# Linear attention: spreading the denominators' reciprocals by transfers through device memory

## The edit

For all passes but the last, SyncE stores the reciprocals (128 partitions x 512) in device memory as soon as they are made, waits for that store, and reads them back in four transfers, each of which copies four rows to 64 partitions: two transfers fill pairs 0 to 3, two fill pairs 4 to 7. They land in the buffer that later takes the remainders (`QS[1]`), so they also wait until the output products of the pass before have read it. VectorE scales from there and no longer from PSUM. ScalarE's rounding of the reciprocals, VectorE's splitting of them and the spreading products are left in the end of the last pass alone. The key-value products with Wo (`kw`) wait for their own PSUM bank's earlier reader in place of the scaling.

```diff
+        rdb = QS[1][:].bitcast(F32)
...
     def pe_part(pe, b, n):
...
                 if first(b):
                     continue
-                if u in SPREAD_AFTER:
-                    pe_spread(pe, b - 1, SPREAD_AFTER.index(u))
                 for i in OUT_AFTER.get(u, ()):
                     pe_out(pe, b - 1, i)
...
                 elif not first(b):
-                    pe.wait_ge(qs_ready, NP_ * b - 1 + i)
+                    pe.wait_ge(kw_lo, NKW * b - 1 + i)
...
     def act_part(act, b, n):
...
-                if j == 0 and not first(b):
-                    act_rd(act, b - 1)
...
     def dve_scale(dve, e, p):
 
-            dve.wait_ge(spread_psum, NP_ * e + p + 1)
+            if e < B - 1:
+                dve.wait_ge(rd_spread[p // 4], 16 * 2 * (e + 1))
+                by = rdb[:, p, :]
+            else:
+                dve.wait_ge(spread_psum, p + 1)
+                by = ps[:, DB + p % 2, :]
             if p >= NQR:
                 dve.wait_ge(qs_lo, NP_ * e + p - NQR + 1)
-            nc.vector.tensor_tensor(qs[:, p % NQR, :], ps[:, DB + p % 2, :], qf[:, p, :], ALU.mult).then_inc(qs_ready, 1)
+            nc.vector.tensor_tensor(qs[:, p % NQR, :], by, qf[:, p, :], ALU.mult).then_inc(qs_ready, 1)
...
     def dve_part(dve, b, n):
             for j in range(NJ):
-                if j == 1 and not first(b):
-                    dve_rdt(dve, b - 1)
...
+        def sync_spread(sp, e):
+
+            sp.wait_ge(rd_ready, e + 1)
+            sp.dma_start(rd_d[e % 2], rd).then_inc(rd_stored, 16)
+            if not first(e):
+                sp.wait_ge(y_psum, NJ * e)
+            sp.wait_ge(rd_stored, 16 * (e + 1))
+            heads = rd_d[e % 2].rearrange("(c r) t -> r c t", r=CT)
+            for g in range(2):
+                for a in range(2):
+                    r = 2 * g + a
+                    sp.dma_start(rdb[LD * a:LD * a + LD, 4 * g:4 * g + 4, :],
+                                 heads[r:r + 1].broadcast_to([LD, 4, S])).then_inc(rd_spread[g], 16)
...
     def sync_part(sp, b, n):
...
+            if not first(b):
+                sync_spread(sp, b - 1)
             sync_unit(sp, 4 * b)
             sync_unit(sp, 4 * b + 1)
...
+    rd_d = nc.dram_tensor("rd_scratch", (2, P, S), F32).ap()
```

More of the change, by code:

```diff
@@ L808, in _, with linear_attention @@
             program(dve, dve_part)
-def linear_attention(nc, x, wo, bo, sel_d, g2, gate, w1, w2, w3, route, y2_d, xf_d, w_d, out, ident, pblk, qs,
+def linear_attention(nc, rd_d, x, wo, bo, sel_d, g2, gate, w1, w2, w3, route, y2_d, xf_d, w_d, out, ident, pblk, qs,
                      plan, y2_stored, z_stored, r1_stored, xf_stored, wh_stored, wl_stored, ahead, linear, w_at, rows_end):
@@ L956, in linear_attention @@
         spread_psum = sem("spread_psum")
+        rd_stored = sem("rd_stored")
+        rd_spread = [sem(f"rd_spread{g}") for g in range(2)]
         qs_ready = sem("qs_ready")
@@ L994, in linear_attention @@
         NRD, NRA = 8 + NP_ + KT, 8
-        SPREAD_AFTER = range(5, 5 + NP_)
         OUT_AFTER = {15: (0, 1)}
@@ L1047, in pe_spread @@
             if p == 0:
-                pe.wait_ge(rdt_ready, e + 1)
+                pe.wait_ge(rdt_ready, 1)
             if p < 2:
@@ L1173, in pe_totals @@
             pe.wait_ge(sel_ready, 1)
-            pe.wait_ge(qs_ready, NP_ * (B - 1))
+            pe.wait_ge(kw_lo, NKW * (B - 1))
             nc.tensor.matmul(ps[:, DB, 0:P], SELT, ONES, start=True, stop=True).then_inc(tot_psum, 1)
@@ L1610, in dve_rdt @@
         def dve_rdt(dve, e):
-            dve.wait_ge(rd_hi, e + 1)
+            dve.wait_ge(rd_hi, 1)
             nc.vector.scalar_tensor_tensor(out=rdT[:], in0=rh.bitcast(F32), scalar=lowm[:, 0:1], in1=rd,
@@ L2110, in build @@
                           (qs[:].rearrange("p a n -> p (a n)"), t['L0_attn_Wk'], pblk, ahead_loaded, wqk_d, t['L0_attn_Wv']), linear)
-        W, w_end = linear_attention(nc, t['L0_attn_x'], t['L0_attn_Wo'], t['L0_attn_bo'], t['sel'],
+        W, w_end = linear_attention(nc, rd_d, t['L0_attn_x'], t['L0_attn_Wo'], t['L0_attn_bo'], t['sel'],
                          t['L0_ffn_g2'], t['L0_ffn_gate'], t['L0_ffn_w1'], t['L0_ffn_w2'], t['L0_ffn_w3'], t['route'],
```

## The computation

```python
qf = relu(q @ proj) + 1e-6              # per head: 512 tokens x 64 features
kf = relu(k @ proj) + 1e-6
kv = einsum('bhnf,bhnd->bhfd', kf, v)
den = einsum('bhnf,bhf->bhn', qf, kf.sum(axis=-2)) + 1e-6
num = einsum('bhnf,bhfd->bhnd', qf, kv)
out = (num / den[..., None])            # heads joined: 512 x 1024
out = out @ Wo + bo
```

## Baseline

| | before |
|---|---|
| time, median of 3 runs | 1580.85 us (1578.67 to 1584.03) |
| the profiled execution, its time | 1581.42 us |
| its span | 1579.6 us |
| PE busy | 1444.9 us (91%) |
| VectorE (DVE) busy | 923.5 us (58%) |
| ScalarE (ACT) busy | 616.1 us (39%) |
| GpSimd (POOL) busy | 431.1 us (27%) |
| moved by DMA | 145.30 MB, mean 92 GB/s |

### Profiler output for the unedited kernel

How to read it: one execution, slowest core, us unless ns; L and a number is a source line. 1 busy time by engine, 2 the same in 40 slices (tenths; PEclk the granted TensorE clock), 3 DMA queues, 4 the chain that set the end, 5 groups by cost and what they waited for, 6 DMA issues and landing times. The chain is left out here.

```text
span 1579.6 us, 27491 instructions
## 1 busy us (share of the span) xinstructions
PE 1444.9 (91%) x9864; PEld 1154.1 (73%) x9864; DVE 923.5 (58%) x2445; ACT 616.1 (39%) x1266; POOL 431.1 (27%) x336
## 2 busy tenths in 40 slices
PE   4789999999998699899998999876999999999997
PEld 4566666676654478687786887765888888888886
DVE  5787777778751666667666766783333333333332
ACT  5135554554566133333334223111333333333332
POOL 2310011011001324425245333112333333333332
PEclk8989999999999799999999999978999999999999
DMA  4935435523730533534434412305722222222222
GB/s 138 232 56 109 87 56 102 107 59 67 156 115 14 173 125 107 157 94 137 140 94 137 111 64 60 117 31 183 245 41 34 42 34 41 35 41 35 41 35 28
DMA packets 97282, 145.30 MB, mean 92 GB/s; under 512 B 12048, under 2 KB 63376, under 8 KB 95872
## 3 DMA queue, kind: packets, MB, share of 16 engines
q1 hardware_dynamic: 77328, 109.71, 26.2%
q0 software_dynamic: 19824, 33.83, 11.2%
HBM read 83.56 MB, written 59.38 MB: 90 GB/s over the span
## 5 line engine op out<-in xcount | busy, mean ns | idle before, releaser
L1923 PE MATMUL ps<-W,xT 128*128 x1206 | 318.9, 400 | 1.1 <-DMA W<-w_scratch 1.1
L575 ACT ACTIVATE prob<-ps 128x512 f32<-128x512 f32 x320 | 188.5, 601 | 169.9 <-PE ps L497 166.5
L2019 DVE TENSOR_TENSOR h<-sl,ps 128x256 f32<-128x256 f32 x201 | 84.8, 422 | 277.1 <-ACT sl L1989 277.1
L1923 PEld LDWEIGHTS ps<-W,xT 128*128 128x128 f32 x1206 | 214.4, 190 | 36.4 <-issue 1.5
L1898 POOL DMA_INDIRECT out<-yo,qs x67 | 106.3, 1587 | 300.0 <-ACT yo L2001 280.5
L463 PE MATMUL ps<-kp,qs 128*128 128x512 f32 (+3 forms) x512 | 171.2, 384 | 9.0 <-DVE maxs L665 7.4
L1989 ACT ACTIVATE sl<-ps 128x256 f32<-128x256 f32 x201 | 77.6, 386 | 242.8 <-PE ps L1923 242.8
L665 DVE CUSTOM_DVE_ANT_0 ps<-ps,causal 128x512 f32<-128x512 f32 (+1 forms) x256 | 156.2, 641 | 24.1 <-PE ps L463 23.2
L463 PEld LDWEIGHTS ps<-kp,qs 128*128 128x128 f32 x512 | 90.8, 197 | 65.9 <-issue 25.3
L491 PE MATMUL ps<-qs,kp 128*128 128x512 f32 (+3 forms) x512 | 137.4, 334 | 1.4 <-DMA qs<-negT 1.4
L105 PE MATMUL ps<-W,hT 128*128 x402 | 129.7, 323 | 0.0
(11 more groups left out here) (244 smaller groups left out, 3261.5 us busy)
## 6 DMA issues: line engine op xcount, KB each, us to landing
W<-w_scratch SPq DMA_DIRECT2D x72, 256.0 KB, 5.8
qs<-qk_scratch SPq DMA_DIRECT2D x96, 128.0 KB
rt<-in_L_ffn_w SPq DMA_DIRECT2D x24, 384.0 KB, 3.7
w_scratch<-whi SPq DMA_DIRECT2D x24, 384.0 KB, 2.5
w_scratch<-wlo SPq DMA_DIRECT2D x24, 384.0 KB, 2.7
qk_scratch<-qk SPq DMA_DIRECT2D x16, 512.0 KB, 5.5
kp<-qk_scratch SPq DMA_DIRECT2D x96, 64.0 KB
x_sb<-in_L_attn_x POOLq DMA_DIRECT2D x8, 512.0 KB, 4.6
```

The source lines that it names most:

```text
L575: nc.scalar.activation(o, w, ACT.Exp, scale=HD ** -0.5).then_inc(exp_done, 1)
L1923: last = nc.tensor.matmul(ps[:, HB + s % 3, :], l, r, start=(n == 0), stop=(n == 5))
L2019: nc.vector.tensor_tensor(h32[s % 2], sl[s % 2], ps[:, HB + s % 3, 256:512], ALU.mult).then_inc(h_ready, 1)
```

## Measured

Change in run time: +4.3%.

The median went from 1582.44 to 1650.43 us (four runs each): ratio 1.0428, 95% interval 1.0412 to 1.0445. The change makes the kernel 68 us slower. Between the reciprocal of the first pass and that of the last lie 506.1 us (593.9 to 1100.0 us) where 439.7 us lay before (590.5 to 1030.2 us): 66.4 us, about 9.5 us in each of seven passes.

What follows compares the result with a forecast made beforehand. The prediction took TensorE, nearly always at work in the linear-attention stage, as the bound: about 25 us lost over seven passes less 13 us of removed products, 12 us slower, 1593 us, between 1568 and 1618 us.

Steps and rivals of the forecast that it cites:

- The side and the path: Whole kernel: slower, chance 0.62; late first scaling delays ScalarE's emptying of value products, whose buffer TensorE needs.
- The failed step: Linear-attention passes: first scaling starts 8.5 to 12 us after the reciprocal, some 10 us, about 5 us later than before.
- the waiting of SyncE's queue: Between reciprocal and first scaling: the issuing queue may still be busy for 0 to 3 us.
- The store: Between reciprocal and first scaling: writing the reciprocals to device memory, priced by a 384 KB store landing in 2.5 us.
- The first two transfers: Ahead of the first scaling: two loads of 512 KB, 3.8 us for one and about 2 us for the other.
- The loss of 3.5 us a pass: Linear-attention stage: mean loss through the later first scaling, in seven passes about 25 us.
- about 5 us of delay: Each pass: the first scaling starts about 5 us later than before; in the last passes all of it is lost.
- That hiding: Passes with weight splitting: ScalarE waits for weights anyway, so TensorE's restart moves by only about 2 us in the pass shown.
- The gain of 13 us: TensorE in the linear-attention stage: 56 spreading products removed, 0.23 us each, 13 us saved.
- the strongest way to a faster kernel: Nearly every pass: transfers land while ScalarE waits for weights, no idling added, 13 us off, 1568 us; faster had 0.26.

## Looking back

### Why the prediction was wrong

**Main cause.** VectorE's first scaling of a pass stands in program order behind transfers that are not there yet: 93.2 us of waiting in seven passes, 13.3 us each. ScalarE rounds that pair before it empties a value product, and TensorE's ring has two banks, so most of the wait reaches TensorE: its idle time behind ScalarE's copies went from 16.8 to 88.2 us. Runs show it from several sides. Without the store and the transfers the kernel took 1575.8 us, a ratio of 0.9949 to the kernel before. With waits of 62 to 67 us, made in three ways (small transfers of 512 B in series, a quarter of the bytes, all bytes without the wait for the store), it took 1620 to 1625 us, ratios of 1.0237 to 1.0260, whatever the traffic, and TensorE stood 57.5 to 62.4 us behind those copies, against 18.9 us without the transfers; with the 93.2 us of the change 1.0428. From 64.0 to 93.2 us of waiting each us cost about one.

**The side and the path: right.** The prediction said slower, by a delay that goes from VectorE by way of ScalarE's emptying of value products to TensorE. The rows of the changed kernel show exactly this chain.

**The failed step: 8.5 to 12 us from the reciprocal to the first scaling, some 5 us later than before.** Measured were 16.4 us in the mean (10.5 to 20.7), against 4.0 us before: 12.3 us later. Of its three terms the waiting of SyncE's queue, put at 0 to 3 us, was 1.5 us. The store was put at about 2.5 us by the median of other stores; it took 2.1 us in the last pass, where no other load or store was under way, but 5.0 to 8.2 us in the six others. In all six GpSimd had sent a load of 512 KB of x on its own queue 0.5 to 2.7 us earlier, and in five SyncE a weight load of 384 KB; in the sixth pass, without that weight load, the store still took 5.6 us. The prediction priced the store by itself; how much each of these transfers held it up no run takes apart. The first two transfers, put at 3.8 us plus 2 us, took 9.2 us from issue to scaling, and still 8.4 us in the undisturbed last pass. Four of 512 KB were under way together; with a quarter of the bytes one landed in 4.1 us in place of 9.3 us.

**The loss of 3.5 us a pass: too small for the same reason.** The prediction took about 5 us of delay, of which ScalarE's own wait for weights would hide some 3 us where weights are split, and nothing in the last passes. That hiding was right. By the idle times of each pass, TensorE's idle time behind the copies grew by 3.0 to 3.9 us less than the delay in the second to fifth pass, and by about 0.6 us less in the other three. But the delay was 12.3 us, and TensorE's idle time grew by 71.4 us, 10.2 us a pass. In the third pass ScalarE went on at 747.4 us, had its weights split some 2 us later and then stood 8.86 us more for the scaling.

**The gain of 13 us: over-sized.** Eight products of 0.23 us in each of seven passes were counted as coming off whole. The removal alone brought 8 us. From the kernel without the store and the transfers to the changed one TensorE's idle time behind the copies grew by 69.3 us (18.9 to 88.2), of some 76 us by the two ratios (0.9949 and 1.0428). The rest fits the slower matmuls behind each long idle time (below), which was read from rows and not tried by itself.

**What the prediction didn't see.** The transfers cost a second time, hidden in the change: weight loads that SyncE issues behind them land late because of their bytes. With all bytes and no wait on VectorE the kernel took 1618.3 us (1.0248), and TensorE stood 28.1 us ahead of the output products, against 1.4 us before; one weight load let ScalarE go on 12.0 us after its issue. With a quarter of the bytes, again without that wait, it took 1577.7 us (0.9964), and TensorE's 1.4 us were back. Whether the order on the queue or the sharing of the DMA engines delays the loads is open. So the strongest way to a faster kernel, transfers that land while ScalarE waits anyway, would not have held either: with the wait taken away a loss of 39 us was left, as 2 MB a pass still went ahead of the weights. The two costs overlap; they don't add up to the 68 us.

The Trainium skill, "DMA: Bandwidth & Descriptors", section "Queues, rings and completion order", says that SyncE and ScalarE each own one row of rings and that each DMA engine takes up the descriptors of a ring in order. The trace fits this: with all bytes and no wait on VectorE, two weight stores and a load issued behind the transfers landed in the order of their issue, after 12.7, 11.9 and 11.9 us.

The Trainium skill, "PSUM — Partial Sum Buffer", section "Engine vs sequencer instructions", calls the queues of ScalarE, VectorE and GpSimd strictly first in, first out. The trace agrees: ScalarE idled for 8.86 us, until 758.06 us, ahead of a rounding, while the value product whose emptying TensorE waited for had been ready since 746.5 us.

### What to carry to other kernels

A product that spreads rows costs TensorE 0.23 us each and lands where the next operation needs it; a round trip through device memory costs its whole latency at the first consumer, so look first at what stands in program order behind that consumer, and on which queue. Price a transfer with what is under way when it is issued, on its own queue and on the others, not by the median of quiet ones, and count as a cost of its own what is issued behind it. When two runs that each take away one suspect stay slow, look for costs that hide each other: here only the kernels without the wait and without most of the bytes came back.

### What the runs showed of the hardware

TensorE's clock after the long idle times. The third pass of the changed kernel: from 745 to 757 us, in which TensorE is nearly idle, from 759.3 to 761.9 us, the first six matmuls, and from 763 us on (us; busy us and instructions of PE, PEld, DVE, ACT, POOL; granted clock; DMA share; GB/s):

```profile
759.30:761.90 2.60, 2.60 (x6) 2.06 (x7) 2.19 (x10) 1.38 (x3) 2.60 (x3) 0.50 1.07 295
745.00:757.00 12.00, 1.51 (x7) 0.93 (x5) 0.00 (x0) 1.76 (x2) 1.79 (x1) 0.65 0.73 189
763.00:768.00 5.00, 5.00 (x50) 3.98 (x49) 4.89 (x5) 2.66 (x5) 3.73 (x3) 1.00 0.15 56
```

After 12.7 us of idling the first matmuls run at 0.50 of the clock, the lower of its two levels (1.2 and 2.4 GHz), and start 0.43 us apart where they are 0.23 us apart at the full one:

```profile
759.80 0.63 PE L106 MATMUL ps<-WK,xnT 128*128 128x512 f32 x1
760.23 0.63 PE L107 MATMUL ps<-WK,xnT 128*128 128x512 f32 x1
...
761.94 0.51 PE L105 MATMUL ps<-WK,xnT 128*128 128x512 f32 x1
762.28 0.40 PE L106 MATMUL ps<-WK,xnT 128*128 128x512 f32 x1
```

Six matmuls that each take 0.2 us longer are some 1.2 us a pass on top of the idle time, an estimate of 8 us in all; a part of it was there before as well, behind the shorter idle times.

The same shows ahead of the output products in the kernel with all bytes and no wait on VectorE. After 4.26 us of idling they run at 0.50 of the clock and start 0.21 us apart; from 771 us on they start 0.12 us apart:

```profile
765.00:768.00 3.00, 2.84 (x13) 2.84 (x14) 3.00 (x9) 0.00 (x0) 2.07 (x2) 0.50 0.01 2
```
